# A four-layer transformer kernel with experts: all second products of the last two jobs as fp16 halves

**Profile.** How to read it: one execution, slowest core, us unless ns; L and a number is a source line. 1 busy time by engine, 2 the same in 40 slices (tenths; PEclk the granted TensorE clock), 3 DMA queues, 4 the chain that set the end, 5 groups by cost and what they waited for, 6 DMA issues and landing times.

```text
span 466.3 us, 19009 instructions
## 1 busy us (share of the span) xinstructions
PE 431.1 (92%) x7773; PEld 363.8 (78%) x7773; DVE 359.2 (77%) x1074; ACT 337.7 (72%) x831; POOL 263.7 (57%) x527
## 2 busy tenths in 40 slices
PE   6859898878879999999999999999999999999995
PEld 5636575756657787888888898888889999999894
DVE  5688999896896995898896668679677758465775
ACT  2566778868886779768778796786878686766562
POOL 4683553141345586785865256765856766697610
PEclk8886999999997999999999999999999999999998
DMA  6940000000000000000000000000000000000000
GB/s 189 385 171 1 6 7 10 10 1 3 5 3 3 13 4 14 3 2 4 25 1 3 6 15 1 3 4 13 3 3 14 4 1 14 3 1 14 1 13 13
DMA packets 8028, 11.53 MB, mean 25 GB/s; under 512 B 600, under 2 KB 7304, under 8 KB 7560
## 3 DMA queue, kind: packets, MB, share of 16 engines
q1 hardware_dynamic: 7944, 10.32, 6.6%
HBM read 9.27 MB, written 1.05 MB: 22 GB/s over the span
## 4 chain that ended last, share of the span: by engine, by line
PE 65%; DVE 18%; ACT 6%; POOL 5%; issue 3%; SPq 1%; DMA 1%; POOLq 0%; DVEq 0%; ACTq 0%
PE bk L717 10%; PE bk L706 8%; DVE m L1150 6%; PE bk L781 6%; PE bk L726 5%; PE bk L783 5%; PE bk L782 5%; PE bk L692 4%; ACT w1f L915 3%; PE bk L730 3%; PE bk L685 2%; PE bk L678 2%; PE bk L625 2%; PE bk L560 2%; PE bk L610 2%
## 5 line engine op out<-in xcount | busy, mean ns | idle before, releaser
L937 ACT ACTIVATE hT<-bk,pk 128x256 f32<-128x256 f32 x256 | 107.0, 481 | 34.0 <-PE bk L783 33.3
L1150 DVE TENSOR_REDUCE m<-bk 128x4 f16<-128x512 f32 (+1 forms) x192 | 105.3, 616 | 9.3 <-PE bk L692 8.9
L915 ACT ACTIVATE w1f<-bk 128x512 f32<-128x512 f32 (+1 forms) x192 | 98.7, 600 | 17.0 <-PE bk L692 16.6
L1297 POOL TENSOR_TENSOR w2f<-hT,w2f 128x256 f16<-128x256 f32 x112 | 75.4, 678 | 57.2 <-DVE w2f L1172 57.2
L717 PE MATMUL bk<-w2f,hT 128*128 128x128 f32 x512 | 78.4, 276 | 0.0
L1172 DVE CAST w2f<-hT 128x256 f16<-128x256 f32 x128 | 49.0, 385 | 30.8 <-ACT hT L937 30.4
L781 PE MATMUL bk<-yhi,w1hi 128*128 128x256 f16 x256 | 70.1, 274 | 0.6 <-POOL ylo L1308 0.4
L783 PE MATMUL bk<-yhi,w1lo 128*128 128x256 f16 x256 | 69.8, 273 | 0.0
L782 PE MATMUL bk<-ylo,w1hi 128*128 128x256 f16 x256 | 69.7, 272 | 0.0
L717 PEld LDWEIGHTS bk<-w2f,hT 128*128 128x128 f32 x512 | 67.2, 191 | 1.7 <-DVE xn L1051 0.2
L706 PE MATMUL bk<-w1f,val 128*32 128x128 f32 (+1 forms) x1536 | 52.1, 278 | 1.4 <-ACT w1f L915 1.4
(11 more groups left out here) (177 smaller groups left out, 977.1 us busy)
## 6 DMA issues: line engine op xcount, KB each, us to landing
w1f<-in_w SPq DMA_DIRECT2D x1, 2048.0 KB, 13.5
w2f<-in_w SPq DMA_DIRECT2D x1, 2048.0 KB, 17.2
pk<-in_pack SPq DMA_DIRECT2D x1, 1690.0 KB, 6.9
xin<-in_x SPq DMA_DIRECT2D x8, 128.0 KB, 2.4
out<-outb SPq DMA_DIRECT2D x8, 128.0 KB, 1.8
ctxT<-in_turned SPq DMA_DIRECT2D x8, 77.0 KB
cin<-in_ctx SPq DMA_DIRECT2D x8, 77.0 KB
hf<-in_half SPq DMA_DIRECT2D x1, 416.0 KB, 9.0
```

The source lines that it names most:

```text
L915: act.activation(probs[0:nk, ring(n, q), :], bank(g, st, q)[0:nk, :], ACT.Exp, scale=SCALE[L]).then_inc(s_exp, 1)
L937: act.activation(hT[:, (g * UNITS + k) % HRING, :], bank(g, st)[:, m * W:(m + 1) * W], ACT.Relu, bias=P("b1")[:, k:k + 1]).then_inc(s_relu, 1)
L1150: dve.tensor_reduce(m8[s][:, i, NT * q:NT * (q + 1), 0], bank(g, st, q)[:, 0:NT * nk].rearrange("p (t k) -> p t k", t=NT), X_AXIS, ALU.max ...
L1297: pool.tensor_tensor(hlo(u), hT[:, (g * UNITS + k) % HRING, :], hhi(u), ALU.subtract).then_inc(s_hlo, 1)
```

**Timings so far.**

| | before |
|---|---|
| time, median of 3 runs | 467.52 us (466.64 to 469.7) |
| the profiled execution: time, span | 468.14 us, 466.3 us |
| PE busy | 431.1 us, 92% |
| DVE, ACT, POOL busy | 359.2, 337.7, 263.7 us |
| chain that ended last: PE, DVE, ACT, POOL, issue | 65%, 18%, 6%, 5%, 3% |
| fp32 second products, L717: PE busy | 78.4 us |
| casts of odd units, L1172: DVE busy | 49.0 us |
| granted PE clock | 0.97 |

**Computes.**

```python
x = x + xattn(layernorm(x), ctx)             # layer A: one head, keys and values are the context
x = x + attention_ffn(layernorm(x), ...)     # layer B: 16 heads, projections mixed from 4 experts per sequence
x = x + rope_xattn(layernorm(x), ctx, ...)   # layer C: 16 heads, 77 keys
x = x + block(layernorm(x), ...)             # layer D: 16 causal heads, then
    y = x + layernorm(attn)
    w = softmax of the top 2 of y @ gate_W   # per token, 8 experts
    h = relu(einsum('nd,edf->enf', y, W1) + b1)        # 8 experts x 512 hidden
    eo = einsum('enf,efd->end', h, W2) + b2
    out = y + layernorm(einsum('ne,end->nd', combine, eo))
```

**Modification.** In jobs 6 and 7 (`ALL = 6`) the even units' second products are made from fp16 halves too, three products in place of one fp32. The halves of the even rows of `W2` are made by four new steps of ACT and DVE each (`even`, lane 6), which go into the `qk` buffers of lanes 3 and 4 once those lanes' last steps are through; the halves of the even units of `h` lie in `val` of the same lanes. DVE makes all of them: in job 6 a cast and a remainder more in each piece, and in job 7 likewise, beside the odd unit's two. Three waits of PE are split: the transposes of the maxima wait for each sequence's maxima, the first scores wait for each bank of the stacked queries and keys, and the products with the values wait for each quarter of the exponentials. `ORDER` (875 steps, now 879) and `TAKEN` are replaced as a whole; the four new steps stand among the steps of the experts of job 4.

```diff
+ALL = 6
 ...
-        return [("proj", lane, n) for n in range(2)] + [("split", lane, n) for n in range(SPLITS)] + [("part", lane, n) for n in range(PARTED)] + [("bias", lane)]
+        return [("proj", lane, n) for n in range(2)] + [("split", lane, n) for n in range(SPLITS)] + [("part", lane, n) for n in range(PARTED)] + [("bias", lane)] + [
+            ("even", lane, n) for n in range(PARTED)]
 ...
-        def hi_done(u):
-
-            return u + 1 + max(0, u - LATE * ODD)
+        def halved_hi(u, even=False):
+
+            return u + 2 * max(0, u - ALL * ODD) + max(0, u - LATE * ODD) + 1 + even
+
+        def halved_lo(u, even=False):
+
+            return halved_hi(u) + (2 if even else 3)
 ...
+        even_hi, even_lo = (qk[s][:].rearrange("p n t w -> p (n t w)") for s in (3, 4))
+        even_h = [val[s][:].rearrange("p n w -> p (n w)").bitcast(F16) for s in (3, 4)]
 ...
                 elif h.endswith("mt"):
-                    pe.wait_ge(s_mred, NQ * (NUMBER[g, ("M", s, h[0], SPS - 1)] + 1))
                     half_bank = o[:].bitcast(F16)
                     for i in range(SPS):
+                        pe.wait_ge(s_mred, NQ * (NUMBER[g, ("M", s, h[0], i)] + 1))
 ...
                 for t in range(NT):
+                    if q_first and i == 0:
+                        pe.wait_ge(*vacated(g, ("stack", s, L), t))
 ...
-                pe.wait_ge(s_exp, NQ * (n + 1))
                 nk = KEYS[L]
                 for q in range(NQ):
+                    pe.wait_ge(s_exp, NQ * n + q + 1)
 ...
             def down(j, k):
                 e, c = divmod(k, CH)
                 o = take_bank(pe, *emptied(j, e)) if c == 0 else products(j, e)
+                if k % 2 == 0 and j >= ALL:
+                    u = j * ODD + k // 2
+                    hi, lo = even_half(0, u), even_half(1, u)
+                    w = slice(k // 2 * D, (k // 2 + 1) * D)
+                    if j == ALL and k == 0:
+                        pe.wait_ge(s_w1lo, SPLITS + 2 * PARTED)
+                    pe.wait_ge(s_hhi, halved_hi(u, True))
+                    for i in range(SPS):
+                        for n, wh in enumerate((even_hi, even_lo)):
+                            mm(o[:, i * D:(i + 1) * D], hi[:, i * T:(i + 1) * T], wh[:, w], start=c == 0 and i == 0 and n == 0,
+                               stop=False, skip_group_check=True)
+                    pe.wait_ge(s_hhi, halved_lo(u, True))
+                    for i in range(SPS):
+                        last = mm(o[:, i * D:(i + 1) * D], lo[:, i * T:(i + 1) * T], even_hi[:, w],
+                                  start=False, stop=False, skip_group_check=True)
+                    last.then_inc(s_down, 1)
+                    return
 ...
                     if i == 0:
-                        on_act, on_dve = evicted(NUMBER[g, ("stack", s, L)])
-                        pe.wait_ge(s_stk_act, on_act)
-                        pe.wait_ge(s_stk_dve, on_dve)
 ...
+                elif kind == "even":
+                    n = st[2]
+                    if n == 0:
+                        for s in (3, 4):
+                            act.wait_ge(s_hop[s], hop(0, "D.cT"))
+                            act.wait_ge(s_y16[s], 2)
+                            act.wait_ge(s_base[s], 1)
+                    act.activation(even_part(even_hi, n), even_of_w2(n), ACT.Copy).then_inc(s_w1hi, 1)
 ...
+                elif kind == "even":
+                    n = st[2]
+                    dve.wait_ge(s_w1hi, SPLITS + PARTED + n + 1)
+                    dve.wait_ge(s_w1lo, SPLITS + PARTED + n)
+                    dve.tensor_tensor(even_part(even_lo, n), even_of_w2(n), even_part(even_hi, n), ALU.subtract
+                                      ).then_inc(s_w1lo, 1)
 ...
                     dve.tensor_copy(hhi(u), hT[:, (g * UNITS + k) % HRING, :]).then_inc(s_hhi, 1)
+                    if g >= ALL:
+                        even = hT[:, (g * UNITS + k - 1) % HRING, :]
+                        dve.wait_ge(s_relu, g * UNITS + k + 1)
+                        dve.tensor_copy(even_half(0, u), even).then_inc(s_hhi, 1)
+                        dve.wait_ge(s_hhi, halved_hi(u, True))
+                        dve.tensor_tensor(even_half(1, u), even, even_half(0, u), ALU.subtract).then_inc(s_hhi, 1)
                     if g >= LATE:
-                        dve.wait_ge(s_hhi, hi_done(u))
                         dve.tensor_tensor(hlo(u), hT[:, (g * UNITS + k) % HRING, :],
                                           hhi(u), ALU.subtract).then_inc(s_hhi, 1)
```

More of the change, by code:

```diff
@@ L119 @@
 ORDER = (
[L120 to L128, removed]
+    "0130014023140100402141410642030123240142626606120106604010306661422012410032113004213020421002001032"
@@ new lines @@
+    "1213201140214304102341201022111042021340012310341031204402031042423106413020161324102313001331101324"
+    "3120431130431124003142020010066623241203102312301223401352553450015552541532554510502451525051520312"
+    "0055133553240504105235032402120133102455312555120011140545354201355253152153023415045051300415250135"
+    "5205515155140552205314505551545052455204452011522524553525050555425011253523125034120443350552155124"
+    "0353152455255001550213501552012021555531502253550154255255421535025500555105520202555555545505555215"
@@ L129 @@
+    "0542255525114525101451552500151255552515155022545000115562151552565555555062505221265555055155250551"
+    "2521555215150552552555551255515255152151555512215555155255521555255525555555555552555555525525555555"
+    "2555552555555555555555555555555555555555555555555555555555555555555555555555555"
 )
 TAKEN = (
-    "0123456701234567102356741023564710235647156023647012356470124356701243670124365701207143260517432605"
-    "1724630517324610473261504723615047253064172350647023546750124367051274356217543612745306142735406213"
@@ L135 @@
[L135 to L139, removed]
@@ L140 @@
-    "7215346721503672150670215670321547053421706514273065174306512430654237065241706254103627541032754613"
-    "2754132750431625074362450731264073152640751324075732405672345672534167325061472530147256314756314056"
-    "2734015267403125640713254067321450736245103764250136"
+    "0123456701234567102356741023564710235647160235402731564027351642075163207516324075136524103756241037"
+    "5612034765120736251037462501372465014367520413672304176253401726534017523410576234150764213570642710"
+    "3546271354265713042615730465273064517236045176231045602314576201345746257013642153704623175042315730"
@@ new lines @@
+    "6412570364172036157420536714053167405316724035617243170463217416372506135720136547031065473150673125"
+    "0457301452457304126530412354152431052431507231507326153072163406724106354210463152046371540263574602"
+    "3127436017234605125341602547160274310527431605734156703415067231570624315720463572046457206571203756"
+    "1240371526403752064352064352012643157024731524763102341760235176023517643051763051726051472630147236"
+    "0145736021547302310547261052473105624730652143065614306514230645127064512016345216035216037421640326"
@@ L143 @@
+    "4150326147532014763206147350615473126570312657401265401526430352064735620175346017532401053624153072"
+    "6453017624305162730416257043621704562730146253074615"
 )
@@ L373, in build @@
         STK_ACT = NT - len(STACK_DVE)
-        def evicted(n):
-            return STK_ACT * (n + 1), len(STACK_DVE) * (n + 1)
         def vacated(g, step, slot):
@@ L448, in hlo, with even_of_w2, even_part, even_half @@
             return halves[:, 15 + 4 * (u % (HRING // 2)), :]
+        even_hi, even_lo = (qk[s][:].rearrange("p n t w -> p (n t w)") for s in (3, 4))
+        even_h = [val[s][:].rearrange("p n w -> p (n w)").bitcast(F16) for s in (3, 4)]
+        def even_of_w2(n):
+            return w2f[:, 8 * n:8 * n + 8, :].rearrange("p (a x) d -> p a x d", x=2)[:, :, 0, :]
+        def even_part(of, n):
+            return of[:, 4 * n * D:4 * (n + 1) * D].rearrange("p (a d) -> p a d", d=D)
+        def even_half(part, u):
+            n = u % (HRING // 2)
+            return even_h[part][:, n * W:(n + 1) * W]
         def lo_of_w2(n):
@@ L722, in down @@
                 hi, lo = hhi(u), hlo(u)
-                pe.wait_ge(s_hhi, hi_done(u))
+                pe.wait_ge(s_hhi, halved_hi(u))
                 for i in range(SPS):
@@ L727, in down @@
                            skip_group_check=True)
-                pe.wait_ge(*((s_hhi, hi_done(u) + 1) if j >= LATE else (s_hlo, u + 1)))
+                pe.wait_ge(*((s_hhi, halved_lo(u)) if j >= LATE else (s_hlo, u + 1)))
                 for i in range(SPS):
@@ L749, in _ @@
                     _, s, L, i = st
-                    if i == 0:
-                        on_act, on_dve = evicted(NUMBER[g, ("stack", s, L)])
-                        pe.wait_ge(s_stk_act, on_act)
-                        pe.wait_ge(s_stk_dve, on_dve)
                     scores(g, st, True)
@@ L1295, in _ @@
                     u = g * ODD + st[2]
```

(2 more changed lines are left out.)

**After the run.** Slower: a run takes 2.6% more time than it did.

The changed kernel takes 480.94 us (median of 4 runs, 478.12 to 481.07) against 467.08 us before: 1.0258 times the time, 95% interval 1.0219 to 1.0296. The ratios and intervals in this document are those on record over the fast runs and need not be the quotient of two medians (here 1.0297). It is slower by 2.6%, outside the predicted range of 460 to 472 us.

The account below looks back on a forecast made before the run. The prediction took TensorE to set the pace in the last two jobs, with VectorE becoming the limit in job 7 after the change. From 467.5 us, +1 (job 7), -1.5 (job 6) and -1 (finer waits) gave 466.0 us, range 460.0 to 472.0.

Parts of the forecast that it names:

- TensorE's saving: Jobs 6 and 7: six fp16 products replace an fp32 unit, saving 0.12 us for each of 32 units, 3.8 us in all.
- VectorE as the limit of job 7: Job 7: VectorE needs 1.58 us per piece against TensorE's 1.31; at worst about 2.4 us lost, taken as +1 us.
- The step that failed is job 6: Job 6: VectorE, busy 21.1 of 34 us, still fits 10.6 us more; most of a 1.9 us gain stays, taken as 1.5.
- The weight steps: Four extra casts and subtractions of the weights fall where TensorE is full and other engines have room; no time charged.
- new order: The new order of all steps: effect unknown to a few us either way, giving the range its width.
- The split waits: Finer waits let TensorE start on the first bank of four; a gain of 1 us.
- The strongest way to slower: VectorE falls behind already in job 6, slowed by GpSimd's work, and stays the limit; about 473 us. Over 1% slower: 0.20.

**Why the prediction was wrong.**

The main cause of the measured outcome, 480.9 us against 467.1, is VectorE in the last two jobs: the change adds a cast and a remainder per piece to its queue, its work there goes from 33.3 to 53.4 us, and jobs 6 and 7, which TensorE had nearly filled in 48.9 us, take 57.0 us. With these casts and remainders left out, and as many products on TensorE as in the change, they took 46.2 us and the kernel 469.8 us; with the halves alone put into the old kernel, in its old order, it took 480.6 us, against 468.4 us without them. The 8.1 us that jobs 6 and 7 lost are most of the 13.0 us between the two profiled spans; 4.7 us lie ahead of the experts, where executions of the same instructions took anything from 151.6 to 157.8 us.

- **TensorE's saving** of 0.12 us per even unit was forecast right: with VectorE's added casts and remainders left out, 2.7 of the 3.8 us showed, in job 7 about all of it (24.5 to 22.5 us), in job 6 0.7 us (24.4 to 23.7 us).
- **VectorE as the limit of job 7** was forecast, but the term was mis-sized. The prediction set 1.58 us of VectorE for one piece against the 1.43 us that a piece took on TensorE before, and took +1 us. The true piece was even a little cheaper, 1.46 us. What was left out is the rest of VectorE's queue in that stretch: it had 17.6 us of work before, where 16 pieces at 0.92 us make 14.7. With the halves it had 26.6 us of work, and the stretch measured 27.9 us, 3.4 us more than before.
- **The step that failed is job 6.** The prediction took a window of 34 us (402 to 436 us), found VectorE busy for 21.1 us, added 10.6 us and said that it fits, with a gain of 1.5 us. But that window held ten microseconds of job 5. Job 6 itself is 24.4 us long and had 15.7 us of VectorE's work; 15.7 + 10.6 = 26.3 us, against some 22.5 us that TensorE would need. It measured 26.8 us of VectorE's work in a job of 29.1 us: a loss of 4.7 us in place of the gain.
- **The weight steps** were called free, since TensorE is full there and the others have room. In the old order they cost 2.7 us in job 4: the first of them held VectorE for 1.85 us until ScalarE had made its half, they put 3.5 us more work into VectorE's queue, TensorE waited 1.8 us for a result that stood behind them, and the stretch went from 33.5 to 36.2 us with the same matmuls. In the new order it took 37.4 us with them and 36.0 us without, in one execution each.
- **The split waits** were to give 1 us. Alone they measured 1.0036 times the time (1.0003 to 1.0069); with the new order, 1.0045 (1.0013 to 1.0078). No gain was shown; the medians lie 1.8 and 2.6 us above the 468.4 us of the kernel before.
- **The strongest way to slower**, that VectorE falls behind already in job 6 and stays the limit to the end, is what happened. It was priced at 473 us and put down to GpSimd's work slowing VectorE. GpSimd's work was a part of it, some 3 us of VectorE's time in job 6 (a mean of 655 ns for an added remainder, 465 ns once GpSimd made none), but not needed for the loss: with GpSimd out of job 6's halving, and its remainders on VectorE, the kernel took 479.9 us, and in the changed kernel job 7, where GpSimd is busy for 5.9 us of 27.9, lost 3.4 us as well.

Why the profile's list of waits points elsewhere: in job 6 its largest entry is TensorE on GpSimd's remainder, 3.7 us. The timeline of GpSimd shows what stood ahead of the longest of them (start us, us, engine, line, operation):

```profile
438.05 0.46 POOL L1288 TENSOR_TENSOR qkf<-qkf,pk 128x128 f32<-128x128 f32 x1
438.58 0.45 POOL L1289 TENSOR_TENSOR qkf<-qkf 128x128 f32<-128x128 f32 x1
438.99 2.25 POOL L1348 TENSOR_TENSOR w2f<-hT,w2f 128x256 f16<-128x256 f32 x3
```

Three remainders run back to back, behind a ranking of the gate's logits that sits ahead of them in the same queue. So the wait for GpSimd was real, but removing it did not help: with those remainders on VectorE the kernel still took 479.9 us. The engine with the least idle time in that job was VectorE, busy for 26.8 of 29.1 us.

Left open: the change's new order with the split waits measured 0.45% above before, and how that divides was not tried beyond the split waits alone. Part of it may be the time ahead of job 0, some 150 us, whose length varies from execution to execution; this is not shown.

**What to carry to other kernels.**

Before work is moved from a full engine to one that "has room", take the stretch in which the new work must be done, no longer, and add all that the receiving engine already does there to what is added: here 15.7 + 10.6 us into 22.5 us. A saving per piece counts only up to the pace of the next engine in the loop, and here every other item in that engine's queue came on top of it. Where the list of waits names an engine, look for the one in the loop that has the least idle time, and take work from it alone to see: here that brought the kernel from 480.9 to 469.8 us, while relieving the engine in the list left it at 479.9.

**What the runs showed of the hardware.**

A remainder on VectorE that reads two SBUF tiles took 0.79 us while GpSimd was making its own remainder, and 0.43 us when GpSimd made none: in job 6 of the changed kernel the rows of L1224 stand at both lengths (timelines of VectorE and, in the second row, of GpSimd).

```profile
432.50 0.59 DVE L1114 SCALAR_TENSOR_TENSOR acc<-bk,comb,acc 128x128 f32<-128x128 f32 x2
433.37 0.67 POOL L1348 TENSOR_TENSOR w2f<-hT,w2f 128x256 f16<-128x256 f32 x1 [1.08 <-DVE w2f L1218]
433.53 0.79 DVE L1224 TENSOR_TENSOR val<-hT,val 128x256 f16<-128x256 f32 x1
437.39 0.43 DVE L1224 TENSOR_TENSOR val<-hT,val 128x256 f16<-128x256 f32 x1
```

The Trainium skill, on the page "SBUF — State Buffer", section "Who interferes with whom", says that a VectorE instruction with two SBUF inputs contends with a GpSimd instruction that reads SBUF. The trace agrees where the two remainders overlap: 0.79 us, against 0.42 to 0.43 us in job 7 from 457 us on, where GpSimd has no instruction until the job's end. The row at 437.39 took 0.43 us beside a shorter ranking step of GpSimd, so not every overlap costs as much. In job 7 VectorE was the limit without this contention.

The time to the first relu of job 0 was 151.6 to 156.2 us in four kernels whose program is the same up to there. In these four it goes with the time that TensorE was granted only the lower of its two clock levels, 1.2 GHz, until then: 23.9 us in the execution with 151.6 us, 27.3 with 153.3, 34.1 with 155.6 and 37.5 with 156.2. A fifth, the changed kernel without the halves, took 157.8 us with 27.3 us at the lower level, so the clock is not all of it. A single profiled execution can therefore differ by some 6 us ahead of the experts for no reason in the program, and the stretches behind it are the ones to compare.
